# Tile loop of a graph-attention layer: six interleaved small products per tile, the shared weight on GpSimd, and half 0's last sum formed by GpSimd and VectorE

## The diff under test

In the tile loop `mark_empty` is no longer done for each tile: a column without upper neighbours is told by its degree (`no_upper`), and `empty` is formed once for each half. `extras` and `own_logits` of the next tile move between the small products of the last one. `weigh_high` moves from ACT to POOL. PE's order changes: `first_rows(1)` now comes behind `lower_rows(0)`, `others(1)` behind `lower_rows(1)`, the product of the upper rows with the self weight behind `lower_rows(3)`, and the upper rows lag by four tiles in place of one. ACT does `exponentials(1)` ahead of `copy_row(1)`. In the first norm one tile's rounding moves ahead, and `norm_input(0, 0)` ahead of the copy of yT. At the end, x1 + h of half 0 is taken into z*h by POOL (`less_x1h`) and into the gain by DVE, in parts, and PE only transposes the result; before, PE added x1h and the gain up in PSUM. Half 0 of the output is stored by one transfer in place of two. New names of semaphores and of `no_upper` (it replaces `c_absent`), and the new body of `mark_no_upper` and `own_logits`, are left out of the diff.

```diff
@@ -269,15 +270,13 @@
                 sp.dma_start(gate_in[:], gate_w).then_inc(gates_loaded, 16)
                 sp.dma_start(bias_in[:], gate_b).then_inc(gates_loaded, 16)
-                sp.wait_ge(first_norm_ready, QT)
-                sp.dma_start(out[:, 0:QT, :], y[0][:, 0:QT, :]).then_inc(stored, 16)
                 sp.wait_ge(vector_norm_ready, QT)
                 sp.dma_start(out[:, HT:HT + QT, :], y[1][:, 0:QT, :]).then_inc(stored, 16)
                 sp.wait_ge(first_norm_ready, HT)
-                sp.dma_start(out[:, QT:HT, :], y[0][:, QT:HT, :]).then_inc(stored, 16)
+                sp.dma_start(out[:, tiles(0), :], y[0]).then_inc(stored, 16)
                 sp.wait_ge(vector_norm_ready, HT - 1)
                 sp.dma_start(out[:, NT - 2, :], y[1][:, HT - 2, :]).then_inc(stored, 16)
-                sp.wait_ge(stored, 80)
+                sp.wait_ge(stored, 64)
             @block.gpsimd
             def _(pool):
...
@@ -343,19 +342,25 @@
                 pool.wait_ge(const_ready, 5)
                 pool.tensor_tensor(ws1[:], head_in[:, WS:WS + D], ident[:], ALU.add).then_inc(ws1_ready, 1)
+                def weigh_high(t):
+
+                    pool.wait_ge(weight_ready, t + 1)
+                    pool.tensor_scalar(g_hi[:, t, :], h[:, t, :], weight[:, t:t + 1], 1.0, ALU.mult, ALU.mult)\
+                        .then_inc(g_hi_ready, 1)
+
                 for t in range(1, AHEAD):
                     mark_absent(t)
                 for t in range(NT):
                     scale_h(t)
+                    weigh_high(t)
                     if t + AHEAD < NT:
                         mark_absent(t + AHEAD)
-                    if t == 4:
+                    if t == 5:
                         add_gates()
-                    if t == 5:
+                    if t == 6:
                         subtract_gates()
-                    if t == 6:
                         round_w()
-                        round_u()
+                round_u()
                 split_w()
                 def first_deviation(u):
...
@@ -402,6 +407,13 @@
                     pool.tensor_tensor(rest[u][:, columns], z[u][:, columns], hT[u][:, columns], ALU.mult)\
                         .then_inc(zh_ready[u], 1)
+                def less_x1h(p):
+
+                    pool.wait_ge(zh_ready[0], p + 1)
+                    pool.wait_ge(x1h_ready[0], 1)
+                    pool.tensor_tensor(rest[0][:, part(p)], rest[0][:, part(p)], x1h[0][:, part(p)], ALU.subtract)\
+                        .then_inc(less_ready, 1)
+
                 def last_deviation(t, ve_ready, ve_count, rs_ready):
                     pool.wait_ge(ve_ready, ve_count)
                     pool.tensor_tensor(yrs[:, t], yve[:, t], minus_half[:, t], ALU.pow).then_inc(rs_ready, 1)
...
@@ -409,7 +421,9 @@
                 pool.tensor_scalar(minus_ident[:], ident[:], -1.0, 1.0, ALU.mult, ALU.mult).then_inc(minus_ident_ready, 1)
                 add_x1(0)
                 add_x1(1)
-                z_of_h(0, slice(0, H))
+                for p in range(2):
+                    z_of_h(0, part(p))
+                    less_x1h(p)
                 z_of_h(1, part(0))
                 z_of_h(1, part(1))
                 last_deviation(tiles(0), zve_ready[0], 1, zrs_ready[0])
...
@@ -453,22 +461,15 @@
                 round_high(1)
                 exponentials(0)
                 round_high(2)
+                exponentials(1)
                 copy_row(1)
-                exponentials(1)
-                weigh_high(0)
                 round_high(3)
                 exponentials(2)
-                weigh_high(1)
                 copy_h(1)
-                round_high(4)
-                exponentials(3)
-                weigh_high(2)
-                for t in range(4, NT):
+                for t in range(3, NT):
                     if t + 1 < NT:
                         round_high(t + 1)
                     exponentials(t)
-                    weigh_high(t - 1)
-                weigh_high(NT - 1)
                 for t in FIRST_SCALAR_ROUNDS:
                     round_low(t)
@@ -481,27 +482,30 @@
                         i = act.activation(x1[:, t, :], y0(t), ACT.Identity, bias=nmr[:, t:t + 1], scale=yrs[:, t:t + 1])
                     i.then_inc(x1_ready[u], 1)
-                def norm_input(u):
-                    act.wait_ge(nmr_ready[u], 1)
-                    act.wait_ge(hN_hi_ready[u], 2)
-                    norm(u, 0)
-                    act.wait_ge(first_hN_hi_ready[u], 2)
-                    norm(u, 1)
+                def norm_input(u, p):
+                    if p == 0:
+                        act.wait_ge(nmr_ready[u], 1)
+                        act.wait_ge(hN_hi_ready[u], 2)
+                    else:
+                        act.wait_ge(first_hN_hi_ready[u], 2)
+                    norm(u, p)
                 def copy_input(u):
                     act.wait_ge(x1T_in_psum[u], 1)
                     act.activation(x1T[u][:], bC[u][:], ACT.Identity).then_inc(h_ready[u], 2)
+                norm_input(0, 0)
                 act.wait_ge(yT_in_psum, 1)
                 act.wait_ge(all_empty_ready, 1)
                 for p in range(2):
                     act.activation(yT[:, part(p)], yT_psum[:, part(p)], ACT.Identity, bias=all_empty[:])\
                        .then_inc(yT_ready, 1)
-                norm_input(0)
+                norm_input(0, 1)
                 for t in SCALAR_ROUNDS:
                     round_low(t)
                 copy_input(0)
-                norm_input(1)
+                norm_input(1, 0)
+                norm_input(1, 1)
                 copy_input(1)
                 def round_m(u, n):
...
@@ -622,18 +626,19 @@
                                              1.0, nlogit[:, t, H:H + 1], ALU.add, ALU.min, nmax[:, t:t + 1])\
                        .then_inc(logit_ready, 1)
-                def mark_empty(t):
+                def mark_empty(half):
+
+
+                    dve.wait_ge(logit_ready, half * HT + HT)
+                    dve.tensor_scalar(empty[:, tiles(half)], nmax[:, tiles(half)], ABSENT / 2, 1.0, ALU.is_ge, ALU.mult)\
+                       .then_inc(empty_ready, 1)
+
+                def extras(t):
                     c = slice(t, t + 1)
-                    dve.wait_ge(logit_ready, t + 1)
-                    dve.tensor_scalar(empty[:, c], nmax[:, c], ABSENT / 2, float(H), ALU.is_ge, ALU.mult)\
-                       .then_inc(empty_ready, 1)
-
-                def extras(t):
-                    c = slice(t, t + 1)
-                    dve.wait_ge(empty_ready, t + 1)
-                    dve.tensor_scalar(extra[:, c], deg[:, c], -1.0, empty[:, c], ALU.add, ALU.add)\
+                    dve.wait_ge(no_upper_ready, t + 1)
+                    dve.tensor_scalar(extra[:, c], deg[:, c], no_upper[:, c], -1.0, ALU.add, ALU.add)\
                        .then_inc(extra_ready, 1)
                 def totals(t):
@@ -664,30 +669,32 @@
                 leaky_row(0)
                 leaky_own(0)
-                own_absent(0)
+                mark_no_upper(0)
+                extras(0)
                 own_logits(0)
                 for t in range(NT + 2):
-                    now, one, two = t < NT, 1 <= t <= NT, t >= 2
+                    now, one, two, more = t < NT, 1 <= t <= NT, t >= 2, t + 1 < NT
                     if now:
                         logits(t)
+                    if t == 2:
+                        leaky_row(1)
                     if t == 0:
                         leaky_own(1)
-                    if t == 2:
-                        leaky_row(1)
-                    if now:
-                        mark_empty(t)
+                    if t == HT - 1:
+                        mark_empty(0)
+                    if t == NT - 1:
+                        mark_empty(1)
                     if one:
                         totals(t - 1)
-                    if now:
-                        extras(t)
+                    if more:
+                        mark_no_upper(t + 1)
                     if one:
                         invert(t - 1)
-                    if t + 1 < NT:
-                        own_absent(t + 1)
+                    if more:
+                        extras(t + 1)
+                        own_logits(t + 1)
                     if one:
                         shared_weight(t - 1)
-                    if t + 1 < NT:
-                        own_logits(t + 1)
                     if two:
                         weigh_low(t - 2)
...
@@ -737,20 +744,23 @@
                     norm_high(u, 0)
                     if u == 0:
                         dve.wait_ge(all_empty_in_psum, 1)
-                        dve.tensor_scalar(all_empty[:], all_empty_psum, 1.0 / H, None, ALU.mult)\
+                        dve.tensor_scalar(all_empty[:], all_empty_psum, 1.0, None, ALU.mult)\
                            .then_inc(all_empty_ready, 1)
                     norm_high(u, 1)
```

(130 more changed lines are left out.)

## What the kernel has to compute

```python
# x: (8, 1024, 128), adj: (1024, 1024) of 0 and 1, the same for all graphs
def attention(x, adj, others_weight, self_weight, att_weight):
    h = x @ others_weight
    u1, u2 = h @ att_weight[:128, 0], h @ att_weight[128:, 0]
    e = u1[:, idx1] + u2[:, idx2]       # (8, 1024, 1024); rows 512 to 1023 repeat one value per column
    e = where(e >= 0, e, 0.1 * e)
    att = softmax(where(adj > 0, e, -9e15), axis=1)
    return einsum('bik,bkl->bil', att, h) + x @ self_weight

def gated_steps(h):                      # 5 times
    m = adj @ h                          # m_in and m_out are equal here
    z = sigmoid([m, m] @ w3.T + b3 + h @ u3.T + bu3)
    r = sigmoid([m, m] @ w4.T + b4 + h @ u3.T + bu3)
    hv = tanh([m, m] @ w5.T + b5 + (r * h) @ u5.T + bu5)
    return (1 - z) * h + z * hv

x = layernorm(x + attention(x, adj, ...))
x = layernorm(x + gated_steps^5(x))
```

## The kernel as it stood

| | before |
|---|---|
| time, median of 3 runs | 127.81 us (127.77 to 128.93) |
| the profiled execution's own time | 127.57 us |
| its span (slowest core) | 125.5 us |
| PE busy | 113.8 us, 91% |
| DVE busy | 77.0 us, 61% |
| ACT busy | 67.9 us, 54% |
| POOL busy | 54.2 us, 43% |
| PE busy in 16.40 to 30.00 us (tile loop) | 11.63 of 13.60 us |
| DVE busy in the same stretch | 12.60 of 13.60 us |
| ACT busy in the same stretch | 12.06 of 13.60 us |
| chain of waits near 115.8 us: four passes of PE over 128x128 (L1049, L1055) | 0.45 us |
| PE busy in 111.70 to 125.50 us (the end) | 8.34 of 13.80 us |

### One profiled run, no edit

One profiled execution on the slowest core, in us unless ns is written; L12 is line 12 of the kernel. 1 busy time (PEld: TensorE's weight loads), 2 busy tenths in 40 slices (PEclk: granted clock), 3 DMA queues, 4 the chain that ended last, 5 costly groups with the idle time before them and its releaser, 6 DMA issues.

```text
span 125.5 us, 1777 instructions; the slowest of 8 cores (124.5 to 125.5 us)
## 1 busy us (share of the span) xinstructions
PE 113.8 (91%) x568; PEld 89.5 (71%) x568; DVE 77.0 (61%) x242; ACT 67.9 (54%) x145; POOL 54.2 (43%) x78
## 2 busy tenths in 40 slices
PE   6989849889998899999999999999999999999920
PEld 6968638868865576867777687776877668788910
DVE  0208499997787367762478714796137962289680
ACT  4012999978984376721577314774237651464241
POOL 3005154677828603492042930419504099540470
PEclk9999999999999999999999999999999999999995
DMA  4899997000000000000000000000000000000005
GB/s 47 142 316 292 339 315 283 8 0 0 3 0 8 0 0 0 0 3 0 0 0 0 5 0 0 0 0 0 0 0 0 5 0 0 0 0 0 0 0 167
DMA packets 2600, 6.07 MB, mean 48 GB/s; under 512 B 416, under 2 KB 1312, under 8 KB 2592
## 3 DMA queue, kind: packets, MB, share of 16 engines
q1 hardware_dynamic: 2448, 5.90, 16.3%
q10 hardware_dynamic: 144, 0.07, 0.2%
HBM read 5.44 MB, written 0.52 MB: 48 GB/s over the span
## 4 chain that ended last, share of the span: by engine, by line
PE 59%; DVE 9%; DMA 8%; issue 8%; POOL 6%; ACT 6%; SPq 2%; DVEq 0%; POOLq 0%; ACTq 0%
PE bank L977 25%; DMA adj_in<-adj_turned 8%; PE bank L986 5%; PE bank L990 5%; PE bank L987 5%; PE bank L1035 4%; PE bank L929 3%; DVE hT L780 3%; POOL absent L295 3%; DVE bank L776 3%; PE bank L1027 2%; PE bank L1022 2%; PE bank L1023 2%; POOL hs L338 2%; ACT x L481 2%
## 5 line engine op out<-in xcount | busy, mean ns | idle before, releaser
L977 PE MATMUL bank<-adjT,hN_hi 128*128 128x512 f32 x80 | 23.0, 401 | 0.3 <-DVE hN_hi L721 0.3
L977 PE MATMUL bank<-adjT,hN_lo 128*128 128x512 f32 x80 | 22.5, 403 | 0.4 <-DVE hN_lo L727 0.4
L387 POOL TENSOR_TENSOR adj_in<-adj_in,hT 128x512 f32<-128x512 f32 x6 | 7.8, 1296 | 29.0 <-ACT adj_in L522 29.0
L977 PEld LDWEIGHTS bank<-adjT,hN_lo 128*128 128x128 f32 x80 | 14.5, 188 | 3.8 <-DVE hN_lo L727 0.9
L977 PEld LDWEIGHTS bank<-adjT,hN_hi 128*128 128x128 f32 x80 | 14.6, 188 | 3.6 <-issue 0.7
L757 DVE TENSOR_TENSOR m_lo<-bank,m_hi 128x512 fp32r<-128x512 f32 x10 | 6.9, 688 | 12.3 <-ACT m_hi L509 12.3
L513 ACT ACTIVATE adj_in<-bank,bias 128x512 f32<-128x512 f32 x10 | 6.9, 689 | 10.9 <-PE bank L990 9.4
L509 ACT ACTIVATE m_hi<-bank 128x512 fp32r<-128x512 f32 x10 | 6.0, 599 | 12.1 <-PE bank L977 12.1
L986 PE MATMUL bank<-m_hi,gate_hi 128*128 128x512 f32 x29 | 12.4, 427 | 0.0
L929 PE MATMUL bank<-hs,prob 128*128 128x128 f32 x64 | 9.3, 288 | 3.0 <-POOL hs L338 2.8
L990 PE MATMUL bank<-m_lo,gate_hi 128*128 128x512 f32 x29 | 11.5, 398 | 0.0
(11 more groups left out here) (135 smaller groups left out, 243.3 us busy)
## 6 DMA issues: line engine op xcount, KB each, us to landing
adj_in<-adj_turned SPq DMA_DIRECT2D x8, 512.0 KB, 10.4
xT<-x_turned SPq DMA_DIRECT2D x1, 512.0 KB, 6.7
gate_in<-gate_w SPq DMA_DIRECT2D x1, 512.0 KB, 13.7
out<-adj_in SPq DMA_DIRECT2D x3, 128.0 KB, 2.2
head_in<-head SPq DMA_DIRECT2D x1, 128.0 KB, 7.6
head_in<-head SPq DMA_DIRECT2D x1, 65.0 KB, 2.5
out<-adj_in ACTq DMA_DIRECT2D x1, 64.0 KB, 2.0
out<-adj_in SPq DMA_DIRECT2D x1, 64.0 KB, 2.0
```

Source lines behind the costliest of these rows:

```text
L387: pool.tensor_tensor(rest[u], rest[u], before(n)[u][:], ALU.mult).then_inc(rest_ready[u], 1)
L977: i = pe.matmul(bM[o][:], part[k][:, q, :], adjT[:, k * HT + q, cols(o)], start=(first and part is parts[0] and q == 0), stop=(last and pa ...
```

## A guess before measuring

It took the tile loop to bound first: the vector engine at 1.89 us a tile, TensorE with slack, then full after tile 3. Terms: 127.8 + 4.9 - 0.5 - 0.8 = 131.4 us; forecast 131.2, range 128.4 to 133.0.

## Measured

The edit cost 6.2% of the run time.

The change made the kernel slower: 136.44 us (median of 4 runs, 136.12 to 136.72) against 127.97 us for the kernel before on the same chip, a ratio of 1.0624 with a 95% interval of 1.0555 to 1.0693. That is 8.0 us by the ratio. The ratio is taken over executions of both kernels in the faster of the two states that a program on all cores shows, so it differs a little from that of the two medians, which lie 8.5 us apart. The profiled execution took 136.17 us; its slowest core has a span of 134.3 us against 125.5.

The account below looks back on a forecast made before the run.

Parts of the forecast that it names:

- The ring of waits: Tile loop: moved products queue behind weighted products, so scalar, vector and tensor engines wait in turn; first adjacency product 4.9 us later.
- The sum of the ring: Tile loop: logits of tile 4 at 23.5 us against 20.53, adjacency products near 37.4 against 32.47, +4.9 us.
- the durations: TensorE in the tile loop: `lower_rows(0)` taken as 1.16 us, `first_rows(1)` as 1.15, `others(1)` as 1.05.
- The lag of four tiles: TensorE after tile 3: full from there, as `upper_self` and all eight upper products come then; no separate size given.
- The gain of DVE's new order: Tile loop, vector engine: one small operation fewer per tile and dependent ones spaced, saving about 0.08 us a tile, 0.6 in all.
- The gains behind the loop: After the loop: about 0.5 us from earlier x1 of half 0, and 0.5 to 0.9 us at the end.
- the case without the ring: Tile loop: row 1 and h reach PSUM early, copies hold ScalarE briefly; about 126.3 us; faster by over 1% given 0.15.
- 1.6 us at the start: Start of the tile loop: first weights earlier, hs(0) at 14.3 us against 15.95 with `others(0)` moved up.
- the gains at the end: Before the candidate product: eight passes in place of twelve, 0.11 us each, and one store fewer; 0.5 to 0.9 us.

## Looking back

### Why the prediction was wrong

The prediction gave 131.2 us with a range of 128.4 to 133.0 and 0.77 for slower. The direction and the chain of waits were right; the size was not, 8.0 us (6.2%) slower in place of 3.4 us.

**The main cause of the outcome.** Two of TensorE's products that the second half of the loop needs, the row logits of the second group and the second half of h, were put behind weighted products that wait for the loop itself. ScalarE, which works in order, waits 3.90 and 3.99 us for them, and VectorE, GpSimd and TensorE wait in turn. With the two products put back ahead of the loop and all else of the change kept, the kernel took 126.95 us (ratio 0.9957); with them behind, 136.44 us (1.0624). Of this the waits alone make 3.8%, and the clock that TensorE loses in and behind them 2.9%.

**The ring of waits: right.** The prediction put the first scaling of h at 14.3 us (measured 14.22), and said that ScalarE would sit first at the copy of the row, then at the copy of h, with the degree of tile 4 behind it. All of this is in the trace.

**The sum of the ring: right only at the full clock.** It put the logits of tile 4 at 23.5 us and the first adjacency product at 37.4 us, 4.9 us later than before. With TensorE kept busy in the waits by 29 small products that nobody reads, these came at 22.3 to 24.4 and at 35.7 to 37.8 us by core, and the kernel took 131.82 us, 1.0337 of before. Against the kernel with the two products back (0.9957) that is 3.8%, 4.9 us.

**The step that failed: the durations.** The prediction took 1.16 us for eight passes and 1.15 us for the row logits from the kernel before, where the granted clock was 1.00, and carried them into a stretch of which it says itself that TensorE idles there. It gave that no price. On the slowest core the clock was at half from 13.4 to 23.5 us, and the same products took 2.07 and 1.91 us. These are links of the ring, so the waits grew as well: the logits of tile 4 came at 26.7 us. The clock was at half again from 26.9 to 33.6 us, and from those logits to the first adjacency product it took 15.3 us, where the kernel with TensorE kept busy took 13.5. That product started at 42.04 us on the slowest core, and at 37.7 us on the core with the highest mean clock (0.973). The missing term is 2.9%, 3.7 us, the difference between the kernel as it stands (1.0624) and the one with TensorE kept busy (1.0337). The other 0.9 us of the miss, as that kernel is 4.3 us over the one before and the prediction said 3.4, lies mostly at the end of the program, as told below. The Trainium skill ("TensorE: Matmul & The Clock Gate", section "HAM oscillation — how this bites in real kernels") describes a kernel whose clock falls in the waits between bursts of products, so that each burst starts slow. The trace agrees behind the first two waits of the slowest core, with 2.07 us in place of 1.16, and not behind its third, of 2.02 us, where the product took 1.16.

**The lag of four tiles: its work counted, its effect on the clock left out.** The prediction counted the upper products only as work that TensorE still has to do after the waits. With the lag alone undone the kernel took 132.22 us (1.0382), so the lag costs 2.4%, about 3 us. On cores with the clock at 1.00 the way from the logits of tile 4 to the first gate product is 22.3 us with the lag and 21.9 without, so the work put off costs about 0.3 us of it. The rest is the clock, as TensorE has less to do between the waits.

**The gain of DVE's new order: under-sized, and worth little.** The prediction had 0.08 us a tile, 0.6 us in all, and left it out of its sum. In the trace logits in the loop's second half follow each other after 1.67 us in place of 1.89, 0.22 us a tile. Even with the ring gone the kernel is only 0.4% faster. With the two products put back, on a core with the clock at 1.00, GpSimd scaled the last tile at 26.13 us, where the kernel before did at 27.83 on the same core, but the first adjacency product started at 31.1 against 31.5. From that scaling to that product it is 3.6 us before, 5.0 with the lag of four tiles and 4.1 with the lag undone, so 0.9 of these 1.4 us are the upper products put off; what makes the rest was not tested.

**The gains behind the loop: the first right by luck, the second missed.** 0.5 us was expected from the earlier x1 of half 0. From the first adjacency product to the first gate product on hT it was 9.44 us before and 8.82 after, 0.6 us less. But with the lag alone undone, and x1 as early as in the change, it is 9.37 us: nearly all of the gain comes with the lag, which had cost more than that ahead of this stretch, and less than 0.1 us is left for x1. From the end 0.5 to 0.9 us was expected, and 0.15 us came on the slowest cores (83.6 us from that gate product to the end before, 83.4 after), less than the 0.5 us by which the cores of one execution differ in this stretch. The candidate product does come 0.5 us earlier, as forecast. But the gain in two halves takes VectorE 0.73 and 0.96 us, where the whole took 0.69, and r times h takes 0.93 in place of 0.69; GpSimd works on operands in SBUF at the same time in each case, and its own two products for half 1 take 1.80 us in place of 1.42. The Trainium skill ("GPSIMD Engine Reference", section "1. Specifications") says that GpSimd's interfaces to SBUF are shared with VectorE and contended when VectorE's instruction has two inputs in SBUF. The trace agrees by these durations; no run tested it by itself.

**Two sums of the prediction.** Its terms, 127.8 + 4.9 - 0.5 - 0.8, give 131.4 us, and the forecast says 131.2. For the case without the ring it names 1.6 us at the start and the gains at the end, which give 125.3 to 125.7 us and not the 126.3 it states; with the two products put back the kernel took 126.95 us.

### What to carry to other kernels

Before a product is moved behind one that waits for the loop, follow who reads it: if a reader stands in an in-order engine ahead of work that feeds the loop, the move closes a ring, and each turn of it is paid in full. Durations of TensorE hold only for the clock they were measured at, so where a change opens idle stretches on it (2.0 to 2.3 us here, where the kernel before had 1.0), work the sum out a second time with the products at half speed; here that made 3.7 us, and the waits themselves 4.9. Slack work of TensorE is worth most where it waits, so it shouldn't be put off past the waits.

### What was not expected of the hardware

The same instructions took 129.8 to 134.3 us by core in one execution, as the clock fell at different moments: in 14 to 30 us the granted clock was 0.57 to 0.82 by core, in the kernel before 1.00 on all eight. With the two moves alone in the kernel before, two of the cores kept 1.00 and others fell to 0.68. A kernel near this edge has its time set by the core with the worst luck.

The length of a wait alone doesn't tell whether the clock falls. The two cores that kept 1.00 had waits of 1.9 and 2.4 us on TensorE. With the two products put back ahead of the loop, one core fell to half from about 20.2 to 23.5 us, and none of TensorE's waits there was over 0.9 us.

29 products that nobody reads made the kernel 2.7% faster, though TensorE was the busiest engine: it had been idle in the wrong place.
